# Cross-attention and feed-forward block: the last norm split anew between three engines, two more first loads in halves, one slab's low part ahead of an addition

**Profiler page.** The page is one execution under the profiler, slowest core; times in us unless marked ns, Lnnn a source line. Parts: engine busy times, 40 slices in busy tenths (PEclk is TensorE's granted clock), DMA queues, the critical chain, the costliest instruction groups (busy, mean ns, idle before and its releaser), DMA issues.

```text
span 1743.6 us, 24837 instructions
## 1 busy us (share of the span) xinstructions
PE 1725.9 (99%) x8613; PEld 1519.3 (87%) x8613; DVE 965.0 (55%) x1495; ACT 692.7 (40%) x1350; POOL 961.1 (55%) x785
## 2 busy tenths in 40 slices
PE   9999999999999999999999999999999999999997
PEld 8888998889999988988988898889888988888886
DVE  3521112634334357875787588667657465555567
ACT  3221212234343357733774377347613233332340
POOL 2546452235555548874867476735534345565557
PEclk9999999999999999999999999999999999999999
DMA  9888886256768668843773477334222312121224
GB/s 276 278 283 270 278 284 223 85 162 212 229 194 275 208 198 294 287 155 129 226 252 109 139 243 225 121 103 142 82 84 85 93 35 73 55 61 48 64 92 147
DMA packets 196567, 296.31 MB, mean 170 GB/s; under 512 B 19216, under 2 KB 158736, under 8 KB 195600
## 3 DMA queue, kind: packets, MB, share of 16 engines
q1 hardware_dynamic: 196496, 295.41, 52.2%
HBM read 197.10 MB, written 98.27 MB: 169 GB/s over the span
## 4 chain that ended last, share of the span: by engine, by line
PE 92%; DMA 3%; DVE 2%; POOL 1%; SPq 1%; issue 1%; ACT 0%; ACTq 0%; POOLq 0%; DVEq 0%
PE bank L1972 29%; PE bank L1973 29%; PE bank L1974 29%; PE bank L2189 5%; DMA tile_region<-in_ctxT 1%; DMA k_ctx_scratch<-small_region 1%; DMA slab_raw<-in_wkv 1%; DMA weight_sums_scratch<-slab_raw 1%; DMA mid_region<-k_latents_scratch 0%; PE bank L2311 0%; DMA small_region_unrounded<-in_slabs 0%; PE bank L2044 0%; POOL act_region L905 0%; POOL slab_raw L916 0%; POOL tile_region L952 0%
## 5 line engine op out<-in xcount | busy, mean ns | idle before, releaser
L952 POOL TENSOR_TENSOR tile_region<-tile_region,small 128x487 f32<-128x487 f32 x224 | 220.9, 1023 | 70.7 <-DVE small L1595 70.7
L1972 PE MATMUL bank<-mid_region 128*128 128x488 f32 (+4 forms) x532 | 219.3, 412 | 1.1 <-DMA mid_region<-k_latents_scratch 0.6
L1974 PE MATMUL bank<-mid_region 128*128 128x488 f32 (+4 forms) x532 | 199.7, 375 | 0.0
L1973 PE MATMUL bank<-mid_region 128*128 128x488 f32 (+4 forms) x496 | 185.9, 375 | 0.0
L1972 PE MATMUL bank<-mid_region,act_region 128*125 128x512 f32 (+3 forms) x448 | 174.8, 390 | 0.1
L1974 PE MATMUL bank<-mid_region,act_region 128*125 128x512 f32 (+3 forms) x448 | 174.4, 389 | 0.0
L1226 ACT ACTIVATE tile_region<-bank,small 128x487 f32<-128x487 f32 x224 | 153.5, 686 | 29.8 <-DVE small L1599 29.8
L1973 PE MATMUL bank<-mid_region,act_region 128*125 128x512 f32 (+3 forms) x418 | 162.9, 390 | 0.0
L936 POOL TENSOR_TENSOR slab_split<-slab_raw,slab_split 128x512 fp32r<-128x512 f32 x64 | 87.3, 1366 | 130.5 <-ACT slab_split L1181 130.5
L1258 ACT ACTIVATE mid_region<-bank 125x512 fp32r<-125x512 f32 x224 | 136.5, 612 | 55.8 <-PE bank L2189 55.8
L1599 DVE TENSOR_REDUCE small<-bank 128x1 f32<-128x487 f32 x224 | 145.9, 652 | 22.5 <-PE bank L1974 22.5
(11 more groups left out here) (243 smaller groups left out, 4336.0 us busy)
## 6 DMA issues: line engine op xcount, KB each, us to landing
slab_raw<-in_slabs SPq DMA_DIRECT2D x112, 256.0 KB, 3.5
q_scratch<-y_region SPq DMA_DIRECT2D x16, 1792.0 KB, 8.1
mid_region<-q_scratch SPq DMA_DIRECT2D x32, 896.0 KB, 6.9
slab_raw<-in_slabs SPq DMA_DIRECT2D x37, 512.0 KB, 3.6
weight_sums_scratch<-slab_raw SPq DMA_DIRECT2D x32, 512.0 KB, 5.0
v_scratch<-slab_split SPq DMA_DIRECT2D x8, 1536.0 KB, 8.0
slab_raw<-weight_sums_scratch SPq DMA_DIRECT2D x48, 256.0 KB, 4.8
mid_region<-v_scratch SPq DMA_DIRECT2D x32, 384.0 KB, 3.2
```

Of the source, the lines that this page charges most:

```text
L952: pool.tensor_tensor(PR[i][:, 0:KEYS], PR[i][:, 0:KEYS], rrow[:, i:i + 1].broadcast_to([P, KEYS]), ALU.mult).then_inc(s_pn, 1)
L1972: pe.matmul(out_ap, w[0], a[0], start=first, stop=False)
L1973: pe.matmul(out_ap, w[0], a[1], start=False, stop=False)
L1974: return pe.matmul(out_ap, w[1], a[0], start=False, stop=last)
```

**Starting point.**

- median of 3 runs: 1746.31 us (1745.16 to 1747.52)
- the profiled execution: 1745.41 us, of which the profile's span is 1743.6 us
- busy share of the span: PE 99%, PEld 87%, DVE 55%, POOL 55%, ACT 40%
- chain that ended last: PE 92%, DMA 3%, DVE 2%, POOL 1%
- TensorE clock granted: 0.998 of full speed

**Reference program.**

```python
def xattn(latents, context, Wq, Wk, Wv, Wo):
    hidden = concatenate([context, latents], axis=1)
    q, k, v = latents @ Wq, hidden @ Wk, hidden @ Wv        # split into heads
    attn = softmax(einsum('bqhgd,bkhd->bhgqk', q, k) * scale)
    return einsum('bhgqk,bkhd->bqhgd', attn, v).reshape(b, q_len, 4096) @ Wo

def ffn(h, gate_w, up_w, down_w, fc1_w, fc2_w, expert_w, gamma, beta):
    routing_weights, _ = top_k(h @ gate_w, 2)
    shared = (relu(h @ up_w) ** 2) @ down_w
    moe = ((h @ fc1_w) @ expert_w) * sum(routing_weights, axis=-1, keepdims=True)
    y = shared + moe @ fc2_w
    return (y - mean(y)) * rsqrt(var(y) + 1e-5) * gamma + beta

x = x + xattn(layernorm(x), ctx, Wq, Wk, Wv, Wo)
x = x + ffn(layernorm(x), ...)
```

**Patch.** Three parts. (1) The second piece of the weights and the second pair of context k-tiles are loaded, split and used in halves, like the first; the third piece's load now stands behind these four halves, and the context loads of the third and fourth pairs stand behind it. (2) In `SEG2`, GpSimd adds beta to row tile 5 one product later, behind the low parts of the first two fc1 slabs. (3) In the last norm VectorE subtracts the mean and multiplies by gamma in one operation ahead of the root and the reciprocal, ScalarE multiplies by the inverse deviation, and GpSimd only adds the residual rows; for the last row tile the first centring comes ahead of the reciprocal.

```diff
--- before.py
+++ after.py
@@ -333,6 +333,14 @@
         U2, CT = [part(YR, 8 * ROWS + i * HALF, HALF) for i in range(2)]
 
         PRAW = [RAWS[0], RAWS[1], part(FB, 3 * PIECE, PIECE)]
+
+
+        def piece_half(s, l):
+            return part(RB, (2 * (s // 2) + l) * PIECE + 512 * (s % 2), 512)
+
+        def piece_half_raw(s):
+            return PRAW[s // 2][:, 512 * (s % 2):512 * (s % 2) + 512]
+
         CRAW = part(FB, 0, NK * SC).rearrange("p (k n) -> p k n", k=NK)
         PR = [part(FB, i * PP, PP) for i in range(QT)]
         XN = [part(FB, s * HID, HID) for s in range(2)]
@@ -429,8 +437,8 @@
         s_qlo = sem("lo_of_queries")
         s_piece = sems("kv_piece_loaded", 3)
         s_first = sems("first_ctx_loaded", 4)
-        s_half = sems("first_piece_half_loaded", 2)
-        s_fhalf = sems("first_ctx_tile_loaded", 2)
+        s_half = sems("first_piece_half_loaded", 4)
+        s_fhalf = sems("first_ctx_tile_loaded", 4)
         s_warm = sem("zeros_made")
         s_ctx = sem("ctx_loaded")
         s_qst = sems("q_stored", 2)
@@ -504,7 +512,8 @@
         s_gz = sem("gate_zeroed")
         s_gs = sem("gate_split")
         s_x2b = sem("x2_beta")
-        s_gm = sem("gamma_applied")
+        s_gm = sem("row_tile_scaled")
+        s_rs = sem("inverse_deviation")
         s_o = sem("out_tile")
         s_oh = sem("last_out_tile_halves")
 
@@ -601,24 +610,23 @@
                     return
                 sp.dma_start(RAWS[p % 2], slabs[slab_no(p)]).then_inc(s_raw[p % 2], 16)
 
-            for s in range(2):
-                sp.dma_start(PRAW[0][:, 512 * s:512 * s + 512], wkv[0, :, 512 * s:512 * s + 512]).then_inc(s_half[s], 16)
+            for s in range(4):
+                at = 512 * (s % 2)
+                sp.dma_start(PRAW[s // 2][:, at:at + 512], wkv[s // 2, :, at:at + 512]).then_inc(s_half[s], 16)
                 sp.dma_start(CRAW[:, s, :], ctxT[0, :, s, :]).then_inc(s_fhalf[s], 16)
-            for k in range(1, 4):
-                if k == 3:
-                    sp.dma_start(CRAW[:, 2 * k:2 * k + 2, :], ctxT[0, :, 2 * k:2 * k + 2, :]).then_inc(s_first[k], 16)
-                    sp.wait_ge(s_plo, 2)
+            sp.dma_start(PRAW[2], wkv[2]).then_inc(s_piece[2], 16)
+            for k in range(2, 4):
+                sp.dma_start(CRAW[:, 2 * k:2 * k + 2, :], ctxT[0, :, 2 * k:2 * k + 2, :]).then_inc(s_first[k], 16)
+            sp.wait_ge(s_plo, 2)
+            sp.dma_start(PRAW[0], wkv[3]).then_inc(s_piece[0], 16)
+            for k in range(4, NK):
+                sp.wait_ge(s_plo, k)
                 sp.dma_start(PRAW[k % 3], wkv[k]).then_inc(s_piece[k % 3], 16)
-                if k < 3:
-                    sp.dma_start(CRAW[:, 2 * k:2 * k + 2, :], ctxT[0, :, 2 * k:2 * k + 2, :]).then_inc(s_first[k], 16)
-            for k in range(4, NK):
-                sp.wait_ge(s_plo, k - 1)
-                sp.dma_start(PRAW[k % 3], wkv[k]).then_inc(s_piece[k % 3], 16)
-            sp.wait_ge(s_flo, 5)
+            sp.wait_ge(s_flo, 6)
             sp.dma_start(CRAW, ctxT[1]).then_inc(s_ctx, 16)
             for b in range(B):
                 sp.dma_start(X8[0:SQ, b, :], x[b * SQ:(b + 1) * SQ, :]).then_inc(s_x, 16)
-            sp.wait_ge(s_plo, NK + 1)
+            sp.wait_ge(s_plo, NK + 2)
 
             def load_piece(j, h):
                 for s in range(2):
@@ -1022,8 +1030,9 @@
                         next_lo(p + 4)
                 if g[:3] in SPLIT_BEHIND:
                     next_lo(SPLIT_BEHIND[g[:3]])
-                if g[0] == "wo_last" and g[2] == 1:
-                    r = g[1]
+                done = {("wo_last", RT - 1, 0): RT - 2, ("wo_last", RT - 1, 1): RT - 1}
+                r = done.get(g[:3], g[1] if g[0] == "wo_last" and g[2] == 1 and g[1] < RT - 2 else None)
+                if r is not None:
                     pool.wait_ge(s_xn, B + r + 1)
                     pool.tensor_tensor(Y[:, r, :], Y[:, r, :], BETA, ALU.add).then_inc(s_x2b, 1)
             def up_sum(step, p, out, a, b, op):
@@ -1070,10 +1079,7 @@
                 down_lo(d)
 
 
-            pool.wait_ge(s_gamma, 16)
             for r in range(RT - 1):
-                pool.wait_ge(s_xn, B + RT + r + 1)
-                pool.tensor_tensor(Y[:, r, :], Y[:, r, :], GAMMA, ALU.mult).then_inc(s_gm, 1)
                 pool.wait_ge(s_gm, r + 1)
                 pool.wait_ge(s_xin[r % 3], 16 * (r // 3 + 1))
                 pool.tensor_tensor(Y[:, r, :], Y[:, r, :], XB[r % 3], ALU.add).then_inc(s_o, 1)
@@ -1107,15 +1113,15 @@
             eps_ap = small[:, 208:209]
 
             def piece_hi(k):
-                act.wait_ge(s_piece[k % 3], 16 * (k // 3 + (k % 3 > 0)))
+                act.wait_ge(s_piece[k % 3], 16 * (k // 3 + (k % 3 == 2)))
                 act.activation(piece(k, 0), PRAW[k % 3], ACT.Copy).then_inc(s_phi, 1)
 
-            for s in range(2):
+            for s in range(4):
                 act.wait_ge(s_half[s], 16)
-                act.activation(part(RB, 512 * s, 512), PRAW[0][:, 512 * s:512 * s + 512], ACT.Copy).then_inc(s_phi, 1)
+                act.activation(piece_half(s, 0), piece_half_raw(s), ACT.Copy).then_inc(s_phi, 1)
                 act.wait_ge(s_fhalf[s], 16)
                 act.activation(HT[0][:, 0, s, 0:SC], CRAW[:, s, :], ACT.Copy).then_inc(s_fhi, 1)
-            for k in range(1, 4):
+            for k in range(2, 4):
                 piece_hi(k)
                 act.wait_ge(s_first[k], 16)
                 act.activation(HT[0][:, 0, 2 * k:2 * k + 2, 0:SC], CRAW[:, 2 * k:2 * k + 2, :], ACT.Copy).then_inc(s_fhi, 1)
@@ -1456,6 +1462,10 @@
             for r, eh in DOWN_LAST:
                 if eh == 1:
                     sqrt_var(r, B + RT + r)
+                if eh == 1 and r < RT - 1:
+                    act.wait_ge(s_xn, B + RT + r + 1)
+                    act.wait_ge(s_rs, r + 1)
+                    act.activation(Y[:, r, :], Y[:, r, :], ACT.Copy, scale=rs[:, r:r + 1]).then_inc(s_gm, 1)
 
 
         @block.vector
@@ -1494,19 +1504,19 @@
 
             link(dve.memset(small[:, 208:209], EPS))
 
-            for s in range(2):
+            for s in range(4):
                 dve.wait_ge(s_phi, s + 1)
-                dve.tensor_tensor(part(RB, PIECE + 512 * s, 512), PRAW[0][:, 512 * s:512 * s + 512],
-                                  f32(part(RB, 512 * s, 512)), ALU.subtract).then_inc(s_plo, 1)
+                dve.tensor_tensor(piece_half(s, 1), piece_half_raw(s), f32(piece_half(s, 0)),
+                                  ALU.subtract).then_inc(s_plo, 1)
                 dve.wait_ge(s_fhi, s + 1)
                 dve.tensor_tensor(HT[0][:, 1, s, 0:SC], CRAW[:, s, :], f32(HT[0][:, 0, s, 0:SC]),
                                   ALU.subtract).then_inc(s_flo, 1)
-            for k in range(1, NK):
-                dve.wait_ge(s_phi, k + 2)
+            for k in range(2, NK):
+                dve.wait_ge(s_phi, k + 3)
                 dve.tensor_tensor(piece(k, 1), PRAW[k % 3], f32(piece(k, 0)), ALU.subtract).then_inc(s_plo, 1)
                 if k < 4:
                     ks = slice(2 * k, 2 * k + 2)
-                    dve.wait_ge(s_fhi, k + 2)
+                    dve.wait_ge(s_fhi, k + 3)
                     dve.tensor_tensor(HT[0][:, 1, ks, 0:SC], CRAW[:, ks, :], f32(HT[0][:, 0, ks, 0:SC]),
                                       ALU.subtract).then_inc(s_flo, 1)
 
@@ -1789,7 +1799,7 @@
             av_lo(NKV * B - 1, B - 1, 1)
 
 
-            dve.wait_ge(s_phi, NK + 2)
+            dve.wait_ge(s_phi, NK + 3)
             dve.tensor_tensor(GT[:, :, NE:2 * NE], gate_raw[:, :].rearrange("p (k e) -> p k e", k=NK),
                               f32(GT[:, :, 0:NE]), ALU.subtract).then_inc(s_gs, 1)
 
@@ -1946,19 +1956,34 @@
                 add_down(c, r, eh)
                 rows_mean_var(c, r, eh, n)
                 if eh == 1 and r < RT - 1:
-                    normalise(r, n, Y[:, r, :], Y[:, r, :])
-
-
-            r = RT - 1
-            reciprocal_sd(r, B + RT + r)
-            dve.wait_ge(s_gamma, 16)
-            dve.wait_ge(s_xin[r % 3], 16 * (r // 3 + 1))
-            for eh in range(2):
+                    if r == 0:
+                        dve.wait_ge(s_gamma, 16)
+                    dve.scalar_tensor_tensor(out=Y[:, r, :], in0=Y[:, r, :], scalar=mv[:, r, 0:1], in1=GAMMA,
+                                             op0=ALU.subtract, op1=ALU.mult).then_inc(s_xn, 1)
+                    dve.wait_ge(s_sd, n + 1)
+                    dve.reciprocal(rs[:, r:r + 1], sd[:, r:r + 1]).then_inc(s_rs, 1)
+
+
+            def centred(r, eh):
+
                 half = Y[:, r, cols_of(eh)]
-                link(dve.scalar_tensor_tensor(out=half, in0=half, scalar=mv[:, r, 0:1], in1=GAMMA[:, cols_of(eh)],
-                                              op0=ALU.subtract, op1=ALU.mult))
+                chain[0] += 1
+                dve.scalar_tensor_tensor(out=half, in0=half, scalar=mv[:, r, 0:1], in1=GAMMA[:, cols_of(eh)],
```

(23 more changed lines are left out.)

**After the run.** The changed kernel took 1740.68 us in the median of 9 runs (1739.24 to 1744.58), the kernel before 1746.27 us in 9 runs beside it (1744.01 to 1749.13).

What follows compares the result with a forecast made beforehand. TensorE, busy 99% of the span, was taken as the bound. Zero from the first loads, 0.9 us from fc1 and 2.6 us from the last norm made 3.5 us together: 1742.8 us, range 1741.2 to 1745.2 us.

Steps and rivals of the forecast that it cites:

- the first loads: Start of the kernel: TensorE's 1.15 us wait goes, but it waits 1.8 us at 75.34 us; counted as zero.
- fc1's slab: First fc1 slab: GpSimd's low part, made before the beta addition, is done near 1337.7 us; all 0.9 us go.
- the last norm: Behind the last product: VectorE's addition earlier, first centring shorter, root hidden; sum 2.6 us.
- VectorE would find GpSimd idle: Last norm: GpSimd has 2.4 us a tile, so VectorE's operation of about 1.5 us finds it idle: 1.15 us earlier.
- the first centring: Last row tile of the last norm: the 1.88 us operation should fall to 0.75 us, 1.1 us gained.
- VectorE's addition of the last product: End of the kernel: VectorE added the last product only near 1734.8 us; it should come 1.15 us earlier.
- the root's wait: Last norm, last row tile: the root runs behind the first centring, 0.3 us gained.
- The reason that the prediction gave for a slower kernel: Smaller loads delay the next context block's load some 2 us, and VectorE collides with GpSimd: 1750 us; slower 0.06.

**Why the time fell by 3.1 to 6.8 us, and which steps of the prediction held.**

The prediction was 1742.8 us, 3.5 us less than before: nothing from the first loads, 0.9 us from fc1's slab, 2.6 us from the last norm. The changed kernel took 1740.68 us, 5.6 us less by the medians and 5.0 us by the means. The median lies 0.5 us below the range that was given, 1741.2 to 1745.2 us; the ratio of 0.9972, applied to the 1746.31 us that the forecast started from, gives 1741.4 us, just inside it. Direction and mechanism of the two gains held. The sum was on the low side, and two steps missed without cost: that VectorE would find GpSimd idle held only for row tiles 0 and 5, and in the changed kernel the gain of the first loads was lost at 265 us, not at 75 us.

**The main cause is the last norm.** GpSimd used to work about 4.8 us on each row tile (times gamma, plus the residual), and VectorE's operations whose inputs lie in SBUF could be drawn out beside it. In the kernel before, the normalisation of row tile 5 took 3.06 us where others of its shape took 0.81 us, beside GpSimd's addition from 1730.58 to 1733.00 us, and the first centring of the last tile 1.88 us instead of 0.75 us, beside the one from 1736.05 to 1738.39 us. The last product had ended and VectorE came to it 1.2 us late. With gamma in VectorE's own operation and the scaling on ScalarE, from the last product's last k-tile to the end 8.16 us pass instead of 10.84 us: 2.68 us, predicted 2.6 us. Term by term: VectorE's addition of the last product comes 0.88 us behind that k-tile instead of 2.03 us (1.15 us, predicted 1.15), the first centring is 1.13 us shorter (predicted 1.1), and 0.4 us are left for the root's wait (predicted 0.3). With this part alone the kernel took 1742.71 us against 1746.33 us (ratio 0.9984, interval 0.9974 to 0.9995), and 8.24 us passed from that k-tile to the end.

**It is GpSimd's second operation, not the new order.** With VectorE's new order kept, but GpSimd multiplying by the inverse deviation again, the kernel took 1747.38 us against 1746.33 us and needed 10.85 us at the end; the operations took 2.68 us instead of 1.28 us and 2.10 us instead of 0.75 us. With the old order and ScalarE's multiplication it took 1743.53 us and needed 8.65 us. So with the new order kept the multiplication's place is worth 2.6 us, and with ScalarE multiplying the order is worth 0.4 us, predicted as 0.3 us; the two do not add. The Trainium skill, SBUF — State Buffer, section "Who interferes with whom", says that a VectorE instruction with two SBUF inputs contends with a GpSimd instruction that reads SBUF, and that one with at most one SBUF input outside the two-port modes does not. This case agrees: in the kernel with GpSimd's scaling the two-input operation took 2.68 us beside an addition of GpSimd, while the addition of a PSUM bank took 0.67 us beside GpSimd's multiplication. The normalisation that took 3.06 us in the kernel before has one SBUF tensor as its input. It took 0.81 us when undisturbed, less than the 1.28 us of the two-input operation of that shape; that it ran in a two-port mode is not shown by a run here.

**That VectorE finds GpSimd idle was wrong for four tiles of six, and did not matter.** The prediction put VectorE's operation on a whole tile at 1.5 us and gave it a margin of about 0.2 us, in every tile, from GpSimd's addition of the tile before. Alone the operation takes 1.28 us, and in the changed kernel it took 1.28, 3.22, 1.92, 1.92, 1.80 and 1.28 us over row tiles 0 to 5: it did collide in tiles 1 to 4. There TensorE had more products to come, and VectorE caught up (it stood idle 1.07 us before the last product). Only the last two tiles set the end. Tile 5 came off narrowly: its operation began at 1728.08 us, GpSimd's addition ended at 1728.25 us, and it still took 1.28 us. A delay like tile 4's, 0.52 us, would still have fitted into the 1.07 us in which VectorE stood idle.

**fc1's slab: the right mechanism, 0.9 us predicted, 1.15 us measured.** In the kernel before, GpSimd added beta to a row tile before it made the slab's low part, which ended at 1337.10 + 2.36 = 1339.46 us; TensorE's first fc1 product began at 1339.57 us. The profile named a VectorE operation as the releaser, but the last of these had ended at 1338.69 us; it was GpSimd. The prediction took the 0.90 us of idle time that stood beside that product. But that time is counted from a modelled end of the transposes. Start to start, from the last transposes to the first fc1 product, the kernel before and four others with the old place of the addition took 1.91 to 1.94 us, and all three kernels with the new place 0.79 us. None of it is lost later: from fc1's first product to the last product's last k-tile are 393.19 us before and 393.21 us after. No kernel had this part alone. With it and the norm the ratio was 0.9974, with the norm alone 0.9984: 1.7 us by the means, the right way, but less than either interval is wide.

**The first loads: predicted zero, and zero within what the runs resolve.** The prediction said that the 1.15 us won near 12 us are waited out at 75 us, where GpSimd's low part of a context block, fed by DMA and ScalarE, releases TensorE, and that the wait would be 1.8 us. With this part alone it was 1.72 us, and the kernel took 1745.59 us against 1746.33 us (ratio 0.9998, interval 0.9985 to 1.0012). The change without this part had the ratio 0.9974 (0.9964 to 0.9984), the whole change 0.9972. The step that missed is the place: in the changed kernel's profile TensorE did not wait at 75 us. GpSimd began the weight sums that it makes ahead of the block's low part at 59.43 us, when their loads had landed, in the kernel before at 62.24 us and with the new loads alone at 61.88 us, and had the low part ready at 72.72 us instead of 75.21 us. So TensorE was 2.37 us ahead, and lost 1.68 us again before 1334 us, mostly in a wait of 1.44 us at 265 us behind a store of keys. That the context block itself landed earlier (ScalarE began it at 27.86 us, before at 29.72 us) does not explain it: in a kernel with the old loads ScalarE began it at 27.13 us, and TensorE waited 1.00 us at 75 us all the same. Whether the new loads had a part in the earlier weight sums stays open. Five kernels with the old loads began the transposes of row tile 4, shortly ahead of fc1, at 1332.57 to 1336.44 us, the new loads alone and the whole change at 1332.92 and 1333.33 us, so the 0.69 us that this one pair of profiles shows are within the spread and no proof of a gain.

**The sum.** 1.15 + 2.68 us are 3.8 us that are shown to belong to the change, a ratio of 0.9978, which lies in the measured interval. The difference is larger, 5.0 us by the means and 5.6 us by the medians; what of the rest belongs to the change stays open.

The reason that the prediction gave for a slower kernel, that the smaller loads push back the next block by some 2 us, did not come: with them alone that block's split began at 30.07 us on ScalarE, in the changed kernel at 27.86 us, and in the five kernels with the old loads at 27.13 to 29.72 us.

**What to carry to other kernels.**

When VectorE's work in the last stage shows one shape of operation with several durations (0.81 and 3.06 us here), look at what GpSimd does at those moments, and try to give some of the work that both do on SBUF tensors to ScalarE before tuning the order: moving one of two GpSimd operations off was worth 2.6 us here, the order 0.4 us. Take the price of a wait from start to start, against a kernel without it, not from the idle time beside the row alone (0.90 us shown, 1.15 us won). A wait at the start is worth its length only if no later wait is set by DMAs at their own pace; look for the next one on the same engine, and expect it in another place in another execution.

**What the runs showed of the hardware that was not expected.**

- The VectorE operation that takes a row tile and gamma from SBUF and a scalar needs 1.28 us for 128x1024 float32 alone, and 0.75 us for 128x512: two halves are 0.2 us dearer than one whole.
- A VectorE operation drawn out beside GpSimd ends as if it had waited for the other's instruction to end: in the kernel with GpSimd's scaling, 1731.33 us to 1734.01 us is GpSimd's end (1732.94 us) and about 1.1 us more; 1736.99 us to 1739.09 us is its end (1738.54 us) and 0.55 us more. The added time is what was left of GpSimd's instruction, less 0.2 us, both times; so it is in the changed kernel's longest one (3.22 us from 1706.53 us: 2.14 us left, 1.94 us added). It goes the other way too: in the kernel before, VectorE's operation at 1725.05 us took its 0.81 us, and GpSimd's addition, recorded from 1725.15 us, took 2.98 us.
- GpSimd's multiplication by one value a row took 1.89 us for 128x1024, its addition of two tensors, undisturbed, 2.34 to 2.42 us.
- Five kernels that are the same up to 1334 us reach that place up to 3.9 us apart (1332.57 to 1336.44 us), with waits of TensorE at 75, 260 to 267 and 644 us in some and not in others.
- A wait of 3.98 us of TensorE, at 110 us in the kernel whose weight sums were put off, was followed by 5.8 us at a granted clock of 0.50, which cost 2.7 us more; behind waits of 1.72 us and less at 75 us the granted clock stayed at 1.00.
